# The coordinate sums of a recommendation tower in three fp32r passes, one bank later

**Profiler page.** One profiled execution on the slowest core, in us unless ns is written; L12 is line 12 of the kernel. 1 busy time (PEld: TensorE's weight loads), 2 busy tenths in 40 slices (PEclk: granted clock), 3 DMA queues, 4 the chain that ended last, 5 costly groups with the idle time before them and its releaser, 6 DMA issues.

```text
span 673.7 us, 11371 instructions
## 1 busy us (share of the span) xinstructions
PE 641.5 (95%) x2738; PEld 476.0 (71%) x2738; DVE 526.1 (78%) x1193; ACT 491.2 (73%) x1597; POOL 333.4 (49%) x294
## 2 busy tenths in 40 slices
PE   0579999999999999999999999999999999999998
PEld 0247777777778777777778777777778777777767
DVE  2447888899883988988884898888894898989950
ACT  2137888888774888878884787888884787888951
POOL 6788858283741828374660837466470606030000
PEclk9998999999999999999999999999999999999999
DMA  6567621313040130404040030404040040000000
GB/s 211 135 176 216 168 67 31 101 11 122 5 127 3 24 107 10 122 3 129 1 130 1 11 122 3 128 2 130 1 121 10 4 123 0 1 0 1 1 0 1
DMA packets 57085, 43.18 MB, mean 64 GB/s; under 512 B 37269, under 2 KB 40202, under 8 KB 56901
## 3 DMA queue, kind: packets, MB, share of 16 engines
q1 hardware_dynamic: 51909, 41.34, 20.8%
q0 software_dynamic: 5120, 1.29, 2.4%
HBM read 40.67 MB, written 1.94 MB: 63 GB/s over the span
## 4 chain that ended last, share of the span: by engine, by line
PE 85%; issue 6%; POOL 5%; DVE 3%; DVEq 0%; DMA 0%; ACT 0%; SPq 0%; POOLq 0%
PE bank L466 20%; PE bank L468 19%; PE bank L467 19%; PE x_ps L431 13%; PE g_ps L489 5%; PE g_ps L479 5%; POOL emb L351 5%; DVE chain L775 3%; PE turn_ps L417 1%; PE bank L526 1%; PE bank L509 1%; PE bank L515 1%; DVE x L754 1%; PE x_ps L526 0%; POOL spread L367 0%
## 5 line engine op out<-in xcount | busy, mean ns | idle before, releaser
L620 ACT ACTIVATE terms<-bank,x_tokens 128x128 f32<-128x128 f32 x1472 | 452.3, 507 | 126.3 <-PE bank L468 117.8
L466 PE MATMUL bank<-w_high,x_high 128*128 128x512 f32 (+1 forms) x640 | 304.7, 476 | 3.2 <-DVE x_low L741 1.8
L468 PE MATMUL bank<-w_high,x_low 128*128 128x512 f32 (+1 forms) x640 | 249.4, 390 | 0.0
L467 PE MATMUL bank<-w_low,x_high 128*128 128x512 f32 (+1 forms) x640 | 248.8, 389 | 0.0
L775 DVE SCALAR_TENSOR_TENSOR chain<-bank,x_tokens,chain 128x128 f32<-128x128 f32 x768 | 216.4, 342 | 28.3 <-PE bank L468 26.9
L754 DVE TENSOR_REDUCE x<-terms 128x64 f32<-128x1600 f32 x128 | 231.5, 1809 | 0.0
L466 PEld LDWEIGHTS bank<-w_high,x_high 128*128 128x128 f32 x640 | 120.6, 188 | 56.1 <-issue 21.7
L467 PEld LDWEIGHTS bank<-w_low,x_high 128*128 128x128 f32 x640 | 120.9, 189 | 43.1 <-issue 20.9
L367 POOL TENSOR_TENSOR spread<-x_tokens,row_mask 128x1248 f32<-128x1248 f32 x16 | 37.6, 2351 | 225.8 <-ACT x_tokens L604 225.7
L351 POOL DMA_INDIRECT emb<-in_tables,ids_block x130 | 125.1, 962 | 30.0 <-issue 28.7
L468 PEld LDWEIGHTS bank<-w_high,x_low 128*128 128x128 f32 x640 | 120.3, 188 | 26.1
(11 more groups left out here) (51 smaller groups left out, 180.5 us busy)
## 6 DMA issues: line engine op xcount, KB each, us to landing
pairs<-x_scratch SPq DMA_DIRECT2D x96, 234.0 KB
firsts<-x_scratch SPq DMA_DIRECT2D x16, 234.0 KB
w<-in_w SPq DMA_DIRECT2D x4, 624.0 KB, 9.3
fields_twice<-x_scratch SPq DMA_DIRECT2D x32, 78.0 KB
pairs<-x_scratch SPq DMA_DIRECT2D x32, 78.0 KB
w<-in_w SPq DMA_DIRECT2D x1, 2496.0 KB, 12.6
emb<-in_tables,ids_block POOLq DMA_INDIRECT x130
x_scratch<-emb SPq DMA_DIRECT2D x16, 72.0 KB
```

The costliest lines, as they stand in the source:

```text
L466: nc.tensor.matmul(ps, high, w1_high[:, ws], start=True, stop=False)
L467: nc.tensor.matmul(ps, high, w1_low[:, ws], start=False, stop=False)
L468: nc.tensor.matmul(ps, low, w1_high[:, ws], start=False, stop=True).then_inc(s_y, 1)
L620: ins = nc.scalar.activation(terms[t % 2][:, :, ACT_FIELDS.index(i)], bank[k % RING][:, S * r:S * (r + 1)], ACT.Copy, scale=x0_tokens[t // ...
```

**Timings so far.**

| | before |
|---|---|
| median of 3 runs | 675.17 us (673.53 to 675.69) |
| the profiled execution: time, span | 675.7 us, 673.7 us |
| mean granted PE clock, share of full | 0.997 |
| PE busy | 641.5 us, 95% |
| DVE busy | 526.1 us, 78% |
| ACT busy | 491.2 us, 73% |
| POOL busy | 333.4 us, 49% |
| chain that ended last | PE 85%, issue 6%, POOL 5%, DVE 3% |
| of it, G at line 479 | 5% |

**Task.**

```python
e = jnp.stack([tbl_0[ids[:, 0]], ...], axis=1)          # 512 x 39 x 16
x0 = xk = e
for s, w, b in layers:                                   # s = 128 three times
    out = jnp.einsum('bid,bjd,ijs->bsd', x0, xk, w) + b[None, :, None]
    outs.append(out)
    xk = out
z = jnp.sum(jnp.concatenate(outs[1:], axis=1), axis=-1)  # 512 x 256
h = jnp.concatenate([z, dense_ctx], axis=1)
h = jnp.maximum(h @ W_top1 + b_top1, 0.0)
h = jnp.maximum(h @ W_top2 + b_top2, 0.0)
y = h @ W_top3
```

**Modification.** x2 and the fields of `spread` are each split into a rounded fp32r part (high) and what remains (low), and G is summed in PSUM from three fp32r products in place of one float32 product. DVE forms the parts of x2 after the second reduction of a tile. ACT rounds the token fields once a group, POOL subtracts to get their low part and writes two `spread` tensors where it wrote one. G of tile t-2 now stands after bank 0 of tile t, where G of tile t-1 stood after bank 9 of tile t. The buffers h1, h2 and y_sb of the dense network now lie in the `terms` buffers.

```diff
-SUM_AT = 9
+SUM_AT = 0
...
+        flat = terms[0][:, :, :].rearrange("p s t -> p (s t)")
+        h1 = flat[:, 0:TOP1 // P * ROWS].rearrange("p (m r) -> p m r", r=ROWS)
...
     # spread_rows, on POOL
-                nc.gpsimd.tensor_tensor(
-                    spread[g % 2][:, :, 0:FIELDS, :],
-                    x0_tokens[g % 2][:, :, :, None].to_broadcast([P, GROUP_TILES, FIELDS, TILE_ROWS]),
...
+                pool.wait_ge(s_thigh, q + 1)
+                nc.gpsimd.tensor_tensor(tokens_low[:, :, :], x0_tokens[g % 2][:, :, :], tokens_high[:, :, :],
+                                        ALU.subtract).then_inc(s_tlow, 1)
+                for part, fields in ((spread_high, tokens_high), (spread_low, tokens_low)):
+                    if part is spread_low:
+                        pool.wait_ge(s_tlow, q + 1)
+                    nc.gpsimd.tensor_tensor(
+                        part[g % 2][:, :, 0:FIELDS, :],
+                        fields[:, :, :, None].to_broadcast([P, GROUP_TILES, FIELDS, TILE_ROWS]),
...
     # sum_coordinates, on PE
-                nc.tensor.matmul(g_ps[:, 0:G_COLS], x2[t % 2][:, :],
-                                 spread[t // GROUP_TILES % 2][:, t % GROUP_TILES, :, :],
-                                 start=True, stop=True).then_inc(s_g, 1)
+                nc.tensor.matmul(g_ps[:, 0:G_COLS], x2_high[t % 2][:, :], high, start=True, stop=False)
+                nc.tensor.matmul(g_ps[:, 0:G_COLS], x2_high[t % 2][:, :], low, start=False, stop=False)
+                pe.wait_ge(s_x2l, u + 1)
+                nc.tensor.matmul(g_ps[:, 0:G_COLS], x2_low[t % 2][:, :], high, start=False, stop=True)\
+                    .then_inc(s_g, 1)
...
-                    if k == SUM_AT and t >= 1:
-                        sum_coordinates(n, t - 1)
+                    if k == SUM_AT and t >= 2:
+                        sum_coordinates(n, t - 2)
...
     # take_tokens, on ACT
+                nc.scalar.copy(tokens_high[:, :, :], x0_tokens[g % 2][:, :, :]).then_inc(s_thigh, 1)
...
     # on DVE, after the second reduction of a tile
+            def part_x2(n, t):
+                u = n * TILES + t
+                dve.wait_ge(s_x2, u * PIECES + 3 * PIECES)
+                nc.vector.tensor_copy(x2_high[t % 2][:, :], x2[t % 2][:, :]).then_inc(s_x2h, 1)
+                dve.wait_ge(s_x2h, u + 1)
+                nc.vector.tensor_tensor(x2_low[t % 2][:, :], x2[t % 2][:, :], x2_high[t % 2][:, :], ALU.subtract)\
+                    .then_inc(s_x2l, 1)
```

More of the change, by code:

```diff
@@ L147, in dlrm_tower @@
         x2 = [sb(f"x2_{n}", [P, S]) for n in range(2)]
-        spread = [sb(f"spread{n}", [P, GROUP_TILES, FIELDS + 1, TILE_ROWS]) for n in range(2)]
+        x2_high = [sb(f"x2_high{n}", [P, S], F32R) for n in range(2)]
+        x2_low = [sb(f"x2_low{n}", [P, S], F32R) for n in range(2)]
+        tokens_high = sb("tokens_high", [P, GROUP_TILES, FIELDS], F32R)
+        tokens_low = sb("tokens_low", [P, GROUP_TILES, FIELDS], F32R)
+        spread_high = [sb(f"spread_high{n}", [P, GROUP_TILES, FIELDS + 1, TILE_ROWS], F32R) for n in range(2)]
+        spread_low = [sb(f"spread_low{n}", [P, GROUP_TILES, FIELDS + 1, TILE_ROWS], F32R) for n in range(2)]
         g_block = sb("g_block", [P, FIELDS + 1, BLOCK_ROWS])
@@ L152, in dlrm_tower @@
         z2 = sb("z2", [P, ROWS])
-        h1 = sb("h1", [P, TOP1 // P, ROWS])
-        h2 = sb("h2", [P, TOP2 // P, ROWS])
-        y_sb = sb("y_sb", [1, ROWS])
+        flat = terms[0][:, :, :].rearrange("p s t -> p (s t)")
+        h1 = flat[:, 0:TOP1 // P * ROWS].rearrange("p (m r) -> p m r", r=ROWS)
+        h2 = flat[:, TOP1 // P * ROWS:(TOP1 + TOP2) // P * ROWS].rearrange("p (m r) -> p m r", r=ROWS)
+        y_sb = terms[1][0:1, :, :].rearrange("p s t -> p (s t)")[:, 0:ROWS]
         warm = sb("warm", [P, 1])
@@ L197, in dlrm_tower @@
         s_x2 = sem("x2_pieces_ready")
+        s_x2h = sem("x2_high_ready")
+        s_x2l = sem("x2_low_ready")
+        s_thigh = sem("tokens_high_ready")
+        s_tlow = sem("tokens_low_ready")
         s_spread = sem("spread_ready")
@@ L366, in spread_rows @@
                     pool.wait_ge(s_g, (q - 1) * GROUP_TILES + 1)
-                nc.gpsimd.tensor_tensor(
-                    spread[g % 2][:, :, 0:FIELDS, :],
-                    x0_tokens[g % 2][:, :, :, None].to_broadcast([P, GROUP_TILES, FIELDS, TILE_ROWS]),
-                    row_mask[:, None, None, :].to_broadcast([P, GROUP_TILES, FIELDS, TILE_ROWS]), ALU.mult)\
-                    .then_inc(s_spread, 1)
-            pool.wait_ge(s_mask, 2 * GROUP_TILES)
+                pool.wait_ge(s_thigh, q + 1)
[7 more added lines that the diff above has]
+                        fields[:, :, :, None].to_broadcast([P, GROUP_TILES, FIELDS, TILE_ROWS]),
+                        row_mask[:, None, None, :].to_broadcast([P, GROUP_TILES, FIELDS, TILE_ROWS]), ALU.mult)\
+                        .then_inc(s_spread, 1)
+            pool.wait_ge(s_mask, 4 * GROUP_TILES)
             spread_rows(0, 0)
@@ L473, in sum_coordinates @@
                 u, q = n * TILES + t, n * GROUPS + t // GROUP_TILES
-                pe.wait_ge(s_x2, u * PIECES + 3 * PIECES)
-                pe.wait_ge(s_spread, q + 1)
+                pe.wait_ge(s_x2h, u + 1)
+                pe.wait_ge(s_spread, 2 * q + 2)
                 pe.wait_ge(s_gsb, u + 1)
-                if t == TILES:
-                    pe.wait_ge(s_z, n + 1 + 1)
-                nc.tensor.matmul(g_ps[:, 0:G_COLS], x2[t % 2][:, :],
-                                 spread[t // GROUP_TILES % 2][:, t % GROUP_TILES, :, :],
-                                 start=True, stop=True).then_inc(s_g, 1)
+                if t == 0:
+                    pe.wait_ge(s_z, n + 1)
+                high, low = (x[t // GROUP_TILES % 2][:, t % GROUP_TILES, :, :] for x in (spread_high, spread_low))
+                nc.tensor.matmul(g_ps[:, 0:G_COLS], x2_high[t % 2][:, :], high, start=True, stop=False)
[3 more added lines that the diff above has]
+                    .then_inc(s_g, 1)
             def layer2(n, fields):
@@ L571, in body @@
                 if not more:
+                    sum_coordinates(n, TILES - 2)
                     top_first(0)
@@ L606, in take_tokens @@
                     .then_inc(s_tokens, 1)
+                act.wait_ge(s_tokens, q + 1)
+                if not (isinstance(n, int) and n * GROUPS + g == 0):
+                    act.wait_ge(s_spread, 2 * q)
+                nc.scalar.copy(tokens_high[:, :, :], x0_tokens[g % 2][:, :, :]).then_inc(s_thigh, 1)
             def take_x1_high(n, g):
@@ L730, in _ @@
                 for tile in range(GROUP_TILES):
-                    nc.vector.tensor_copy(spread[n][:, tile, FIELDS, :], row_mask[:, :]).then_inc(s_mask, 1)
+                    nc.vector.tensor_copy(spread_high[n][:, tile, FIELDS, :], row_mask[:, :]).then_inc(s_mask, 1)
+                    nc.vector.tensor_scalar(spread_low[n][:, tile, FIELDS, :], row_mask[:, :], 0.0, None,
+                                            ALU.mult).then_inc(s_mask, 1)
             def split_w1(c):
@@ L797, in behind @@
                             reduce_piece(n, t - 1, piece)
+                        if first + PIECES_AFTER[at] == PIECES and PIECES_AFTER[at]:
+                            part_x2(n, t - 1)
                     if (tile, at) == X1_LOW_AT and ahead:
@@ L808, in body @@
                         reduce_piece(n, TILES - 1, piece)
+                    part_x2(n, TILES - 1)
             for t in range(2):
```

**Effect.** Slower: a run takes 6.2% more time than it did.

The changed kernel took 715.78 us (median; 715.57 to 717.01) beside 674.35 us of the kernel before on the same chip: a ratio of 1.0616, with a 95% interval from 1.0591 to 1.0641. It is 41 us slower.

What follows compares the result with a forecast made beforehand. PE's matmuls were taken to bound the loop, as long as DVE keeps up. From 675.2 us, less 6.4 (cheaper G) and 3 (its new place), plus 2.8 (start), came 668.6, stated as 669 us; range 663 to 676 us.

Steps and rivals of the forecast that it cites:

- G in three fp32r passes: PE, each of 64 tiles: three passes take 0.44 us instead of 0.54 us, saving 6.4 us in all.
- The split: DVE, each tile: two dependent operations on 128x128, at most 0.34 us each, likely 0.5 us together.
- its later groups: GpSimd (POOL) after the start: left idle by later groups, so its added work costs only about 2.8 us, once.
- The way to the other side: Split costs DVE 0.7 us; each group's first tile stalls 0.7 us more, 11 us, for 677 us; slower: chance 0.10.
- The gain of 3 us from the new place of G: PE, each group's first tile: G after bank 0 hides most of a 0.48 us wait; about 0.2 us for 16 groups.
- The start: POOL on the chain at the start: a second spread and a small subtraction add about 2.8 us, once.

**Why the prediction was wrong.**

The main cause: the cast and the subtraction that split x2 wait for GpSimd. They need 0.23 and 0.29 us, but took 0.52 and 0.69 us on average, 44 us more in all, and the excess lay in the tiles in which GpSimd had a vector instruction under way. With both replaced by reductions that read one SBUF tensor (the second leaves the subtraction out), and all else as in the changed kernel, the kernel took 676.4 us in place of 715.8 us. So 39 of the 41 us lost are this wait. The Trainium skill, page "SBUF — State Buffer", section "Who interferes with whom", says that VectorE shares one pair of SBUF ports with GpSimd, and that a cast in a 2-port mode, and an operation with two SBUF inputs beside a GpSimd instruction that reads SBUF, block against GpSimd, while an operation with one SBUF input outside those modes does not. By that rule, with the cast in such a mode, these two forms had to be stretched and the reductions not; the traces agree, with 0.52 and 0.69 us against 0.29 us.

Point by point (a group step is the time from one group's low part of x1 to the next one's):

- G in three fp32r passes: the estimate was 0.44 us in place of 0.54 us, and 0.44 us was measured. Right.
- The split was priced as two dependent operations of together 0.5 us, at most 0.7 us. This is the step that failed. Alone they do take 0.52 us, but the trace shows 1.21 us on average (0.52 + 0.69). The price was taken from an operation that reads PSUM and one SBUF column; that form took 0.33 to 0.35 us in all 64 cases of the changed kernel, 23 of them beside a TENSOR_TENSOR of GpSimd, so it could not show the wait. What GpSimd does at that moment was not asked: its later groups were put down as idle, while its doubled spread is what the split then waits for. With one spread tensor the kernel took 686.4 us, and with the split alone added to the kernel before, 680.9 us.
- The way to the other side that was named, a late low part of x1 that stalls each group's first tile, is the path by which the larger part of the loss came: PE waited there 22.8 us in 12 groups, up to 2.5 us each, where the kernel before has a single wait of 1.8 us. Its size was bounded too low (0.7 us a group), since it knew no stretched operation. Another 9 us lie in the first group, where the cast of 8.3 us held up G itself. Some stalls also lower the clock: after one of 2.5 us PE ran for 3 us at 1.2 GHz. The Trainium skill, page "SBUF — State Buffer", in the same section, has whichever engine comes second wait until the other's instruction is done, which fits the cast that ended 0.08 us after a spread; it does not fit the 8.3 us cast, which waited through five GpSimd instructions. There the measurement decides.
- The gain of 3 us from the new place of G did not come. In the changed kernel without the split (the reductions write the rounded x2, the remainder is left out) the group step was 36.0 us beside 36.25 us before, less than the 0.4 us that four cheaper G alone save. The gain was taken from a wait of 0.48 us in a group's first tile; that was idle time of the weight load, and the product behind it started only 0.21 us late (first rows below: 0.44 us after the one ahead of it, where 0.23 us is the usual step). This wait did shrink: the weight loads waited 1.4 us in all for VectorE's chain in place of 9.9 us. But with G gone from in front of a group's first bank, PE came there just as the low part of x1 was written. In the kernel without the split that part was done at 307.98 us, and the group's first product started 0.25 us after it, 0.24 us late (second rows below); the other groups behind the first were late by 0.1 to 0.4 us. So the wait moved to another bank and stayed about as long.
- The start was priced at 2.8 us. Without the split the first group step grew by 4.1 us, with the reductions by 5.1 us, and in the changed kernel by 14 us. GpSimd's pair products ended 2.2 us later, somewhat less than priced; the rest goes with the clock. In the kernel with the reductions PE stood 5.0 us instead of 1.6 us, and its clock was still at 0.50 from 54 to 58 us, where before it was at 1.00.

The rows for the new place of G, in the kernel before:

```profile
310.98 0.39 PE L468 MATMUL bank<-w_high,x_low 128*128 128x512 f32 x1
311.42 0.50 PE L466 MATMUL bank<-w_high,x_high 128*128 128x512 f32 x1
```

and in the changed kernel without the split:

```profile
307.76 0.40 PE L487 MATMUL bank<-w_high,x_low 128*128 128x512 f32 x1
308.23 0.49 PE L485 MATMUL bank<-w_high,x_high 128*128 128x512 f32 x1
```

So the 4 us at the start and the small gain in the loop cancel (674.2 us without the split), and the wait of the split is all that is left: 39 us and, beside them, about 2 us.

**What to carry to other kernels.**

The price of a small VectorE operation is not complete without its operands and GpSimd's timeline: here a subtraction of two SBUF tensors cost up to 2.1 us instead of 0.3 us beside GpSimd, and a cast from SBUF to SBUF up to 8.3 us instead of 0.2 us. The profile's mean of one instruction hides it unless shortest and longest are compared. Where GpSimd is busy in the same stretch, a form with one SBUF input (a reduction over one element, 0.29 us in all 128 cases here, or an operand in PSUM) is worth a try, even if it is nominally slower. No run here forms the remainder of x2 in such a form, so a kernel with both parts right and without the wait is not shown. GpSimd was busy 49% of the time before, and work moved onto it was still not free: with the split in place, its second spread made the difference between 686.4 and 715.8 us.

The excess is no measure of the loss. Beside the kernel before, 44 us of excess went with 41 us lost, 27 us (one spread) with 13 us, and 15 us (the split alone added) with 7 us; what went along with the loss is PE's wait for the low part of x1, 22.8, 12.0 and 3.5 us in these three.

**What the runs showed that was not expected.**

A cast of 0.23 us lasted 8.34 us when GpSimd ran five instructions without a gap; in other tiles the cast got through between two such instructions, after 0.79 us. What decides whether it does was not tried.

A subtraction that began at 328.98 us, while GpSimd was issuing an indirect DMA (328.62 to 329.56 us), did not finish before the pair product that started at 329.58 us, 0.6 us later, was done. The stretch goes with the vector instruction behind the issue. In the changed kernel eight subtractions began during an issue that a vector instruction followed within 0.02 us, and seven of them took 1.9 to 2.1 us; the eighth had begun 0.05 us into the issue and took 0.29 us. Seven more began during an issue with no vector instruction right behind it, and all took their 0.29 us. Why the instruction behind reaches back before its recorded start stays open.

The chain of waits books these stretches as issue time and not as VectorE's: for the group of the subtraction at 328.98 us it has, in the changed kernel,

```profile
329.33 1.63 issue
330.96 0.43 DVE chain L814 x2
332.00 0.75 DVE x_low L771
```

where 329.33 to 330.96 us lies within the stretched subtraction (328.98 to 331.04 us).
